# State space layer on one Trainium2 core: decays spread by DMA as rows, a second projection bank, and B and C convolved on TensorE

### Which function is being tuned?

```python
z, xbc, dt = split(x @ in_proj)                 # 256, 256 + 64 + 64, 4 heads
xbc = silu(causal_conv(xbc, conv_w, taps=4) + conv_b)
xh, B, C = split(xbc)                           # 256, 64, 64
dt = softplus(dt + dt_bias); dA = dt * -exp(A_log)
h[t] = exp(dA[t]) * h[t-1] + dt[t] * xh[t] B[t]^T   # per head, 64 x 64
y = h[t] C[t] + xh * D
y = y * silu(z); y = y * rsqrt(mean(y*y) + eps) * norm_w
out = y @ out_proj                              # added to the residual
```

### What does the change do?

- **Decays.** The first block now also forms running sums of dA within each chunk (a matmul with `upto`), keeps them in `scalars` in place of dA, transposes them into rows and stores them in DRAM (`rows_dram`). In the pipeline `load_rows` spreads each tile's rows by DMA over all partitions (`wide`, 1 MB) and over the two heads of a pair (`pairs`, twice 256 KB). ScalarE makes the segment decays: for each head a Relu of own running sum minus row, into one of two `seg_ps` banks, then one exp with scale -1; the decays of C are an exp of `pairs`. The fade and seg matmuls and GpSimd's `segments` are dropped.
- **Two PSUM banks** for projections, used in turn; a fill waits for the drain of the fill before the last. Cb moves into `turn_ps`, and VectorE's cb waits for the whole chunk_in.
- **B and C.** The four taps are folded into four weight matrices (`bc_w`), and BC is projected by four accumulating matmuls over shifted windows of `xh`, which gets a halo of three columns. It is moved from two tiles ahead to one tile ahead, behind Z1. ScalarE takes silu with the bias straight from PSUM. The copy, the first tap and three convolution steps for BC are dropped.
- **Order.** On ScalarE the decays run one chunk further ahead of their use; on VectorE keep goes ahead of skip, and X1's first step behind skip.

```diff
+ROWS = SUBS * HEADS * CH
+rows_dram = nc.dram_tensor(name + "_rows", (1, NT * ROWS), F32, kind="Internal").ap()
...
+sp.wait_ge(rows_made, 1)
+sp.dma_start(rows_dram.rearrange("o (b r t) -> (o r) b t", b=SUBS, t=CH), rows_out[:]
+             ).then_inc(rows_kept, 16)
+sp.wait_ge(rows_kept, 16)
...
+nc.tensor.matmul(sum_ps[2][:], upto[:], flat, start=True, stop=True).then_inc(sums_done, 1)
...
+pe.wait_ge(run_done, 1)
+for b in range(SUBS):
+    last = nc.tensor.transpose(turn_rows[:, b, :], run[:, chunk(b, CH)], const.ident[:])
+last.then_inc(run_turned, 1)
...
+for j in range(TAPS):
+    nc.vector.tensor_scalar(diag[:, j, :], const.ident[:], conv_w[:, 2, j:j + 1], None, ALU.mult
+                            ).then_inc(taps_step, 1)
...
+nc.vector.tensor_tensor(bc_w[:], in_w[:, 4 * CH:5 * CH].unsqueeze(1).to_broadcast([CH, TAPS, CH]),
+                        taps_ps[:], ALU.mult).then_inc(taps_step, 1)
...
+nc.vector.tensor_copy(run[:], sum_ps[2][:]).then_inc(run_done, 1)
+nc.vector.tensor_copy(scalars[:, :, RUN, :], sum_ps[2][:].rearrange("p (s h) -> p s h", h=HEADS)
+                      ).then_inc(dt_step, 1)
+dve.wait_ge(run_turned, 1)
+nc.vector.tensor_copy(rows_out[:], turn_rows[:]).then_inc(rows_made, 1)
...
+wide = [part.sb(f"wide{k}", [CH, SUBS, HEADS, CH]) for k in range(2)]
+pairs = [part.sb(f"pairs{k}", [CH, SUBS * HALVES, CH]) for k in range(2)]
...
-pre_ps = part.ps("pre_ps", [CH, TILE])
-seg_ps = part.ps("seg_ps", [CH, HEADS, CH])
-fade_ps = part.ps("fade_ps", [CH, HALVES, CH])
-turn_ps = part.ps("turn_ps", [CH, 3, CH])
-cb_ps = part.ps("cb_ps", [CH, CH])
+pre_ps = [part.ps(f"pre_ps{k}", [CH, TILE]) for k in range(2)]
+seg_ps = [part.ps(f"seg_ps{k}", [CH, HEADS, CH]) for k in range(2)]
+turn_ps = part.ps("turn_ps", [CH, 4, CH])
...
+ORDER = ("Z0", "Z1", "BC", "MS", "X0", "X1", "OUT")
...
+def bank_free(t, what):
+    if isinstance(t, int):
+        if fill(t, what) < 2:
+            return pre_drained, 0
+        t, what = FILLS[fill(t, what) - 2]
+        if what.startswith("OUT"):
+            return added, adds(t) + 1
+        return pre_drained, drains(t, what) + 1
+    if what == "Z1":
+        return added, adds(t - 1) + 1
+    if what == "Z0":
+        return pre_drained, drains(t - 1, "X1") + 1
+    return pre_drained, drains(t, ORDER[ORDER.index(what) - 2]) + 1
...
+sp.wait_ge(halo_done, LEAD + t)
+sp.dma_start(xh[k][:, here:here + TILE], normed_dram[:, chunk(at)]).then_inc(xh_loaded[k], 16)
...
+def load_rows(t, k):
+    at = placed(sp, t)
+    sp.wait_ge(mix_exp, LEAD + SUBS * (t - 1))
+    sp.dma_start(wide[k][:].rearrange("p u h t -> p (u h t)"),
+                 rows_dram[0:1, bass.ds(at * ROWS, ROWS)].to_broadcast([CH, ROWS])
+                 ).then_inc(wide_loaded[k], 16)
+    by_pair = rows_dram[0:1, bass.ds(at * ROWS, ROWS)].rearrange("o (g q t) -> o g q t", q=2, t=CH)
+    for q in range(2):
+        sp.dma_start(pairs[k][NS * q:NS * (q + 1), :, :],
+                     by_pair[:, :, q, :].to_broadcast([NS, SUBS * HALVES, CH])
+                     ).then_inc(wide_loaded[k], 16)
...
-def into_pre(t, what, pairs):
-    pe.wait_ge(pre_drained, LEAD + fill(t, what))
+def into_pre(t, k, what, pairs):
+    drained, count = bank_free(t, what)
+    pe.wait_ge(drained, LEAD + count)
     for n, (lhs, rhs) in enumerate(pairs):
-        last = nc.tensor.matmul(pre_ps[:], lhs, rhs, start=(n == 0), stop=(n == len(pairs) - 1))
+        last = nc.tensor.matmul(bank(t, k, what)[:], lhs, rhs, start=(n == 0), stop=(n == len(pairs) - 1))
     last.then_inc(pre_filled, 1)
...
+if what == "BC":
+    pe.wait_ge(halo_done, LEAD + r + 1)
+    into_pre(t, 1 - k, what, [(bc_w[:, j, :], xh[k][:, tap(j):tap(j) + TILE]) for j in range(TAPS)])
+    return
+into_pre(t, k if what in ("X0", "X1") else 1 - k, what,
+         [(in_w[:, col:col + CH], xh[k][:, here:here + TILE])])
...
-def decays(t, k, u):
...
 pe.wait_ge(cb_done, LEAD + c)
-nc.tensor.matmul(cb_ps[:], b_t[k][:, cols], c_t[k][0:NS, cols], start=True, stop=True).then_inc(cb_raw, 1)
 pe.wait_ge(xdt_done, LEAD + c)
 pe.wait_ge(b_tok_done, LEAD + c)
+nc.tensor.matmul(turn_ps[:, 3, :], b_t[k][:, cols], c_t[k][0:NS, cols], start=True, stop=True)
...
     chunk_in(t, k, 0)
     if before:
         chunk_out(t - 1, 1 - k, SUBS - 1)
-    decays(t, k, 1)
     chunk_in(t, k, 1)
     chunk_out(t, k, 0)
-    decays(t, k, 2)
     if after_this:
         prepare(t, "Z0", t + 1, 1 - k)
     chunk_in(t, k, 2)
     if after_this:
         prepare(t, "Z1", t + 1, 1 - k)
+        prepare(t, "BC", t + 1, 1 - k)
     chunk_out(t, k, 1)
-    decays(t, k, 3)
     if before:
-        mean_square(t, "MS", t - 1)
+        mean_square(t, k, "MS", t - 1)
     chunk_in(t, k, 3)
     if after_next:
         prepare(t, "X0", t + 2, k)
     chunk_out(t, k, 2)
     if after_next:
         prepare(t, "X1", t + 2, k)
-    if after_this:
-        decays(t + 1, 1 - k, 0)
-    if after_next:
-        prepare(t, "BC", t + 2, k)
     if before:
-        project(t, "OUT", t - 1)
-for what in ("X0", "X1", "BC"):
+        project(t, k, "OUT", t - 1)
...
-act.wait_ge(conv_done, LEAD + CONV * (r + 1))
-nc.scalar.activation(b_t[k][:], conv[0:NS, 2, :], ACT.Silu).then_inc(silu_done, 1)
+act.wait_ge(pre_filled, LEAD + fill(t, "BC") + 1)
+both = bank(t, 1 - k, "BC")
+nc.scalar.activation(b_t[k][:], both[0:NS, :], ACT.Silu, bias=conv_b[0:NS, 2:3]).then_inc(silu_done, 1)
 for copy in range(2):
-    nc.scalar.activation(c_t[k][NS * copy:NS * (copy + 1), :], conv[NS:2 * NS, 2, :], ACT.Silu
-                         ).then_inc(silu_done, 1)
+    nc.scalar.activation(c_t[k][NS * copy:NS * (copy + 1), :], both[NS:2 * NS, :], ACT.Silu,
+                         bias=conv_b[NS:2 * NS, 2:3]).then_inc(silu_done, 1)
+act.wait_ge(silu_done, LEAD + SILUS * (r + 1))
+act.sem_inc(pre_drained, 1)
...
+def decays(t, k, u):
     c = 4 * t + u
-    act.wait_ge(fade_done, LEAD + c + 1)
+    if u == 0:
+        act.wait_ge(wide_loaded[k], 3 * 16 * loads(t, k))
+        act.wait_ge(now_done, LEAD + t + 1)
+    act.wait_ge(mix_done, LEAD + c - 1)
+    for h in range(HEADS):
+        last = nc.scalar.activation(seg_ps[u % 2][:, h, :], wide[k][:, sub(u), h, :], ACT.Relu,
+                                    bias=now[k][:, sub(u), RUN, h:h + 1], scale=-1.0)
+    last.then_inc(gap_done, 1)
     act.wait_ge(y_done, LEAD + c - SUBS + 1)
-    nc.scalar.activation(c_fade[u][:], fade_ps[:], ACT.Exp).then_inc(c_exp, 1)
-    act.wait_ge(seg_done, LEAD + c + 1)
-    nc.scalar.activation(seg_ps[:], seg_ps[:], ACT.Exp).then_inc(mix_exp, 1)
+    nc.scalar.activation(c_fade[u][:], pairs[k][:, HALVES * sub(u):HALVES * (sub(u) + 1), :], ACT.Exp
+                         ).then_inc(c_exp, 1)
+    act.wait_ge(gap_done, LEAD + c + 1)
+    nc.scalar.activation(seg_ps[u % 2][:], seg_ps[u % 2][:], ACT.Exp, scale=-1.0).then_inc(mix_exp, 1)
...
-    decays(t, 1)
+    decays(t, k, 2)
     if before:
         squares(t - 1)
-    decays(t, 2)
+    decays(t, k, 3)
     if after_this:
         silus(t, 1 - k)
-    decays(t, 3)
     if before:
-        rstds(t, "MS", t - 1)
+        rstds(t, k, "MS", t - 1)
     if after_next:
-        taken(t, "X0", 0)
-        taken(t, "X1", 1)
+        taken(t, k, "X0", 0)
+        taken(t, k, "X1", 1)
     if after_this:
-        decays(t + 1, 0)
-    if after_next:
-        taken(t, "BC", 2)
-taken(-2, "X0", 0)
-taken(-2, "X1", 1)
-taken(-2, "BC", 2)
+        decays(t + 1, 1 - k, 0)
+    if after_this:
+        decays(t + 1, 1 - k, 1)
...
+def halo(r, k):
+    dve.wait_ge(silu_done, LEAD + SILUS * r)
+    dst, src = (slice(TILE, TILE + TAPS - 1), slice(0, TAPS - 1)) if back else (
+        slice(0, TAPS - 1), slice(TILE, TILE + TAPS - 1))
+    nc.vector.tensor_scalar(xh[k][:, dst], xh[1 - k][:, src], keep[:, bass.ds(r, 1)], None, ALU.mult
+                            ).then_inc(halo_done, 1)
...
-dve.wait_ge(cb_raw, LEAD + c + 1)
+dve.wait_ge(turned, LEAD + c + 1)
 dve.wait_ge(mix_done, LEAD + c - 1)
-nc.vector.tensor_tensor(cb[u % 2][:], cb_ps[:], upto[:], ALU.mult).then_inc(cb_done, 1)
-dve.wait_ge(turned, LEAD + c + 1)
+nc.vector.tensor_tensor(cb[u % 2][:], turn_ps[:, 3, :], upto[:], ALU.mult).then_inc(cb_done, 1)
...
 chunk_in(t, k, 0)
 if known(t) > 1:
-    add(t - 1, "OUT", t - 2)
-if after_this:
-    convolve(t + 1, 1, (1,))
+    add(t - 1, 1 - k, "OUT", t - 2)
 if before:
     chunk_out(t - 1, 1 - k, SUBS - 1)
-    skip(t, t - 1, 1 - k)
 dve.wait_ge(state_done, LEAD + SUBS * HEADS * t)
 nc.vector.tensor_scalar(state[:], state[:], keep[:, bass.ds(t, 1)], None, ALU.mult
                         ).then_inc(state_kept, 1)
+if before:
+    skip(t, t - 1, 1 - k)
+if after_this:
+    convolve(t + 1, 1, (1,))
 chunk_in(t, k, 1)
 dve.wait_ge(state_kept, LEAD + t + 1)
 if after_this:
     convolve(t + 1, 1, (2, 3))
 chunk_out(t, k, 0)
-if after_this:
-    convolve(t + 1, 2, (1, 2, 3))
 if after_next:
     tail(t + 2)
 chunk_in(t, k, 2)
 chunk_out(t, k, 1)
 chunk_in(t, k, 3)
 if after_next:
+    halo(t + 2, k)
```

(45 more changed lines are left out.)

153 lines of the change are left out of this document (78 added, 75 removed).

### What did one profiled run look like?

One profiled execution on the slowest core, in us unless ns is written; L12 is line 12 of the kernel. 1 busy time (PEld: TensorE's weight loads), 2 busy tenths in 40 slices (PEclk: granted clock), 3 DMA queues, 4 the chain that ended last, 5 costly groups with the idle time before them and its releaser, 6 DMA issues. The chain is left out here.

```text
span 9381.4 us, 115465 instructions
## 1 busy us (share of the span) xinstructions
PE 7875.5 (84%) x26503; PEld 3655.9 (39%) x26503; DVE 7106.6 (76%) x9882; ACT 4763.9 (51%) x8521; POOL 5043.7 (54%) x3150
## 2 busy tenths in 40 slices
...
DMA packets 288121, 541.07 MB, mean 58 GB/s; under 512 B 40236, under 2 KB 41848, under 8 KB 283160
## 3 DMA queue, kind: packets, MB, share of 16 engines
...
## 5 line engine op out<-in xcount | busy, mean ns | idle before, releaser
L1076 POOL TENSOR_TENSOR m_seen<-m_state,m_c_wide 128x1024 f32<-128x1024 f32 x1024 | 2405.5, 2355 | 539.4 <-DVE m_state L984 513.0
L752 PE MATMUL m_y_ps<-m_seen,k_ident 128*128 128x512 f32 x4096 | 2104.1, 638 | 1.9 <-POOL m_seen L1076 1.9
L860 ACT ACTIVATE m_fade_ps<-m_dt,m_decay 128x512 f32<-128x512 f32 x2051 | 1396.2, 688 | 1171.0 <-DVE m_state L984 1166.1
L984 DVE TENSOR_TENSOR_SCAN m_state<-m_fade_ps,m_carried,m_driven 128x512 f32<-128x512 f32 x1536 | 1887.9, 1267 | 100.1 <-ACT m_fade_ps L860 100.1
L752 PEld LDWEIGHTS m_y_ps<-m_seen,k_ident 128*128 128x128 f32 x4096 | 798.8, 200 | 854.4 <-issue 778.6
L1536 ACT ACTIVATE at_weight<-at_score_ps,at_below 128x512 f32<-128x512 f32 x1024 | 703.5, 687 | 641.7 <-PE at_score_ps L1474 520.5
L959 DVE TENSOR_TENSOR m_driven<-m_dtu,m_b_ps 128x1024 f32<-128x1024 f32 x768 | 919.7, 1204 | 19.1 <-DVE m_state L984 15.6
L741 PE MATMUL m_b_ps<-m_bc,m_pick 128*128 128x512 bf16 x770 | 303.6, 401 | 575.6 <-DVE m_driven L959 574.8
L1561 DVE TENSOR_TENSOR at_w_low<-at_weight,at_w_high 128x512 f16<-128x512 f32 x1024 | 727.7, 711 | 35.2
L984 DVE TENSOR_TENSOR_SCAN m_state<-m_fade_ps,m_carried,m_pooled 128x512 f32<-128x512 f32 x512 | 633.2, 1268 | 48.2 <-ACT m_fade_ps L860 45.6
L1068 POOL TENSOR_TENSOR m_pooled<-m_dtu,m_b_copy 128x1024 f32<-128x1024 f32 x256 | 602.5, 2354 | 18.5 <-DMA m_b_copy<-rows_dram 16.8
...
## 6 DMA issues: line engine op xcount, KB each, us to landing
m_c_wide<-rows_dram SPq DMA_DIRECT2D x1027, 256.0 KB, 3.2
m_b_copy<-rows_dram SPq DMA_DIRECT2D x257, 256.0 KB, 4.0
...
normed_dram<-ln_normed SPq DMA_DIRECT2D x97, 256.0 KB, 2.0
m_normed<-normed_dram SPq DMA_DIRECT2D x66, 256.0 KB, 3.5
...
m_again<-normed_dram SPq DMA_DIRECT2D x32, 256.0 KB, 3.5
```

Of the source, the lines that this page charges most:

```text
L752: nc.tensor.matmul(y_ps[h][:], const.ident[:], seen[:, n % AHEAD, h, :], start=False, stop=(n == NS - 1)).then_inc(y_done, 1)
L860: nc.scalar.activation(fade_ps[k % BANKS][:], dt[v][:, h, :], ACT.Exp, scale=decay[:, h, n:n + 1]).then_inc(fade_done, 1)
L984: nc.vector.tensor_tensor_scan(state[:, n % AHEAD, h, :], fade_ps[(2 * n + h) % BANKS][:], source, carried[v][:, h, n:n + 1], ALU.mult, AL ...
L1076: nc.gpsimd.tensor_tensor(seen[:, n % AHEAD, :, :], state[:, n % AHEAD, :, :], c_wide[:, n % AHEAD, :].unsqueeze(1).to_broadcast([CH, HALV ...
```

### How fast was the old version?

| | us |
|---|---|
| median of 3 runs (lowest to highest) | 9385.36 (9383.15 to 9387.46) |
| profiled execution | 9383.14 |
| its span | 9381.4 |
| forward pass of the scan (`sf`) in it | 7017 to 7965 |
| weights, dt and sums of the backward pass | 7965 to 8049 |
| backward pass (`sb`) | 8049 to 8998 |
| busy over the whole span: TensorE, VectorE, ScalarE, GpSimd | 7875.5, 7106.6, 4763.9, 5043.7 |

### What was predicted before the run?

No engine was full, so a cross-engine chain of waits was taken to set each tile: 28.39 to 26.02 us, less 0.22 for the clock, 62 tiles, less 12 us ahead of the loops: 121 us saved, 9264 us, range 9150 to 9385.

### Faster or slower?

Faster: a run takes 0.83% less time than it did.

The changed kernel takes 9311.2 us (median of 4 runs, 9296.9 to 9315.6) against 9386.4 for the one before: a ratio of 0.9917, with a 95% interval of 0.9900 to 0.9934. So it is faster, by 75 us where 121 were forecast. The profiled execution took 9296.9 us. It reached the forward pass 11.6 us earlier than the profiled one of before, in stages that the change does not touch; within the passes the two profiles differ by 75 us, as the medians do.

A forecast was written before the change was run, and what follows sets the result against it.

The forecast's parts named there:

- From there to the second square 2.58: Tile's chain, GpSimd's gates: from the start of the gates to the start of the second square, 2.58 us.
- VectorE can go on after the last transpose, at 1.09: Start of a tile's chain: VectorE's go-ahead comes 1.09 us after TensorE's first chunk; cb behind it ends at 1.38.
- the loop that the text had as 0.5 us behind the chain: VectorE's loop through X0's convolution and state updates: ends near 26.6 us, wanted at 27.1, so 0.5 us in hand.
- the chain: Sequence of dependent steps across engines, from TensorE's first chunk to the next tile's, predicted to set a tile at 26.02 us.
- So the tile I walk is a typical one: Kernel before: the walked tile of 28.39 us stands for all, as 31 keep-to-keep steps are 28.52 us each.
- y_ps and Z0 are not [on the chain], since TensorE waits afterwards: TensorE: a clock fall at y_ps or Z0 costs nothing, because TensorE then stands 2.5 us before BC.
- 0.22 a tile was held back: Allowance for TensorE's clock falls: the gain of 2.37 us per tile was counted as 2.15.
- The rival: Clock rival: falls behind waits before BC and the output projection; two per tile make it 75 us slower, 9460; chance 0.14.
- most tiles: Sign of being wrong: low-clock stretches in most tiles, with the B/C matmuls over 4 us.
- One sign of being right: TensorE's longest waits would be before B/C, for the gate, and before the output projection, for norm.
- TensorE's work as the bound: Rival: neither BC nor the output projection waits, tiles some 21 us plus 2, 9062 us; chance 0.12 with all between.
- Gives it all back: Rival: keep still slowed, Relus that don't overlap and a clock fall in most tiles, 9366 to 9402 us; chance 0.08.

The follow-up runs named there:

- e2: Changed kernel with X1's first convolution step on VectorE moved from behind the skip to behind the second chunk's first part: 9302.6 us.
- e11: Changed kernel with decays in SBUF, filler matmuls in three TensorE waits, X1's first step moved later, and GpSimd's first-chunk fade behind xdd: 9285.9 us.
- e5: Changed kernel with decays in SBUF and unread filler matmuls in TensorE's three waits, before the state product, y_ps and BC: 9292.6 us.
- e4: Changed kernel with every projection in one PSUM bank, each waiting for the drain before it: 9625.6 us.
- e9: Changed kernel with VectorE's earlier order at a tile's start: X1's first convolution step, state updates, skip, then keep: 9304.6 us.
- e6: Changed kernel with decays in SBUF and BC, in its own PSUM bank, moved from behind Z1 into two waits at the tile's start: 9198.6 us.
- e7: e6 plus the fourth decay step ahead of the squares and X1's first convolution step behind the second chunk's first part: 9063.8 us.
- e12: e7 plus GpSimd's fade of a tile's first chunk moved behind its xdd: 9033.4 us.
- e3: Changed kernel with decays in four SBUF buffers and the fourth chunk's decay step moved ahead of the two squares: 9310.0 us.

### Why was the forecast right in sign and 47 us off?

**Mis-sized: the two places where GpSimd and VectorE run beside each other.** "From there to the second square 2.58" measured 2.98, since the forecast itself moved X1's convolution step beside the gates and kept the price they had without it. "VectorE can go on after the last transpose, at 1.09" measured 1.35, and 1.85 in every second tile: the loop that the text had as 0.5 us behind the chain (VectorE's last two steps) in fact sets the start. Gates 0.40, start 0.22 (the gates begin at 5.93 us instead of 5.71), the second tile's 0.57 halved 0.28: 0.90 a tile, times 62 is 56 us. e2's gates and undisturbed tile show the first, e11 the last; the 0.22 is read from the timeline only.

**The tile that was walked.** "So the tile I walk is a typical one" does not hold. It is one without a fall; 25 of 58 tiles of the kernel before have a fall at y_ps and take 0.97 us more. So "y_ps and Z0 are not [on the chain], since TensorE waits afterwards" was wrong in the kernel before, and it is wrong in 22 tiles of the changed one.

**The clock**: 0.22 a tile was held back (14 us). The mean step of both passes is 27.34 us, and tiles of 26.65 and 27.22 in turn would give 26.94: 0.40 a tile, 25 us, so the forecast was 11 short. (e5 shows 18.6 in the time, with its longer first steps in it.) The rival was right about the wait: in 7 tiles without a fall at y_ps TensorE waited 2.23 us before BC, and 1.70 us were lost. The argument against it, that a fall at y_ps ends in the wait before BC, was right in 28 tiles of 50. BC takes over 4 us in 28 of the 58 tiles, where the prediction had named "most tiles" as a sign of being wrong. One sign of being right failed: in most tiles TensorE's longest wait is the one before y_ps (1.32 or 1.61 us), not those before BC and the output projection. The rule that the prediction takes from the Trainium skill, TensorE: Matmul & The Clock Gate, section HAM oscillation, that every round starts cold after a wait, holds in most tiles of the changed kernel, not in all: behind the wait before y_ps the clock fell in 50 of 58 tiles, and in the kernel before in 25 of 58.

**Terms that cancel.** The passes' openings grew by 8.8 us (73.8 to 78.5 and 74.4 to 78.5 from the first load of normed tokens to the loop's first) where 12 were forecast, 3 less. The mean step of before is 28.52, not 28.39: 8 us more to gain. (The falls alone would make it 28.82; the short first and last steps of a pass bring it down again.) From the loop's first load to the first keep the passes take 22.3 and 22.8 us instead of 28.7 and 29.9, 13 us less, where the forecast took the ends of a pass as unchanged; what shortened it was not traced. 9264 + 56 + 11 - 3 - 8 - 13 = 9307, measured 9311. Chain and clock together were 67 us off; that only 47 are left is luck, from terms that the forecast did not look at.

**What the parts are worth.** Only the second bank (e4) and VectorE's order (e9) were taken back one at a time. How the 75 us divide between the decays from rows and the folded B and C was not tested.

**Confirmed within 0.12 us** (forecast in brackets): keep 0.35 (0.34); Relus 0.29 apart (0.28), decay step 2.07 (2.02); table and gate 1.94 (1.94); BC 3.74 (3.70); b_t, c_t, table 3.50 (3.52); Ln to norm 1.43 (1.50); norm to OUT 2.62 (2.50); OUT to the next tile 1.91 (1.92). No engine waits for the spread rows, which land in 4.4 us.

**The rivals.** "TensorE's work as the bound" named the right obstacle, BC behind the gate: e6, which takes it away, brings 113 us. That e7 and e12 come close to that rival's time (9062) is chance, as they hold other steps too and have VectorE next to the bound. "Gives it all back" fell, though e3 and e9 show a mean tile that does not follow the chain.
